# Inputs, output weights, values and mask of a latent attention's preparation rearranged

## The diff under test

Inputs of the preparation get fixed places in memory (some in the experts' stage's gaps), and their loads are issued within the experts' last pass; so are the statistics of tokens' first half and the scaling of the first two groups (steps 12, 14 and 15 of the last pass). The outputs' product moves from the preparation's end to its beginning. Values come from turning the latent tile kvT, not from a product of their own. Mask: its three steps are spread over the groups, and in the attention it is added on VectorE while the scores move from their bank to prob, not by a matmul into the bank; the maximum and the exponentials then read prob. The odd head's multiplication by the reciprocal goes from VectorE to GpSimd. ScalarE's turn of the even head's copy comes before the exponentials.

```diff
-        def act_pass(act, it, first=False):
+        def act_pass(act, it, first=False, last=False):
             for i in range(STEPS):
+                if last and i in (LAST_NORM + 2, LAST_NORM + 3):
+                    norm_scalar(act, li.norm, i - (LAST_NORM + 2), e.X, True)
...
+                        done = early_statistics(ve, e.stats, e.X, g, GROUPS - 1)
+                        if g == 1:
+                            li.norm.link(ve, done)
+                if last and i == LAST_NORM:
+                    norm_statistics(ve, li.norm, 0, e.X, LN_EPS, True)
...
+        def sp_latent(sp, i):
+            if i == 3:
+                sp.wait_ge(x_plus, BATCHES)
+                sp.dma_start(li.wo[:], ins["w_o2"]).then_inc(li.out_in, 16)
+            if i == 6:
+                sp.wait_ge(up_split, (PASSES - 1) * SLOTS)
+                sp.wait_ge(down_split, (PASSES - 1) * SLOTS)
+                sp.dma_start(li.ctxT[:], ins["ctxT"].rearrange("(k p) t -> p k t", p=P)).then_inc(li.ctx_in, 16)
+            if i == 9:
+                sp.wait_ge(cw_ready, 2)
+                sp.wait_ge(cwT_out, GROUPS)
+                sp.dma_start(li.uqT[:], ins["uqT"]).then_inc(li.absorb_in, 16)
+                sp.dma_start(li.uvT[:], ins["uvT"]).then_inc(li.out_in, 16)
+            if i == 11:
+                sp.dma_start(li.ukT[:], ins["ukT"]).then_inc(li.absorb_in, 16)
+                sp.dma_start(li.wkvc[:], ins["wkvc"]).then_inc(li.ctx_in, 16)
+                sp.dma_start(li.wkr[:], ins["wkr"]).then_inc(li.ctx_in, 16)
+                sp.dma_start(li.wdq[:], ins["wdq"]).then_inc(li.wdq_in, 16)
...
+        def pe_outputs(pe):
+            pe.wait_ge(li.out_in, 32)
+            for p in range(PAIRS):
+                for odd in range(2):
+                    mm = pe.matmul(wv_ps[p // 2][odd * KVC:(odd + 1) * KVC, (p % 2) * D:(p % 2 + 1) * D],
+                                   li.uvT[:, 2 * p + odd], li.wo[:, 2 * p + odd], start=True, stop=True)
+            mm.then_inc(wv_done, 1)
...
-        def pe_keys(pe, g):
-            pe.wait_ge(ctx_in, 48)
+        def pe_latent(pe, g):
             if g == 0:
+                pe.wait_ge(li.ctx_in, 48)
                 pe.wait_ge(a_lo, 4)
             else:
                 pe.wait_ge(key_out, 2 * g)
             for k in range(KT):
-                mm = pe.matmul(kvT_ps[:], wkvc[:, k], ctxT[:, k, columns(g)], start=(k == 0), stop=(k == KT - 1))
+                mm = pe.matmul(kvT_ps[:], li.wkvc[:, k], li.ctxT[:, k, columns(g)], start=(k == 0), stop=(k == KT - 1))
             mm.then_inc(kvT_done, 1)
+        def pe_keys(pe, g):
+            pe.wait_ge(kvT_sb, g + 1)
             if g > 0:
                 pe.wait_ge(val_out, g)
             for b in range(GROUP):
-                t = g * GROUP + b
-                for k in range(KT):
-                    mm = pe.matmul(kv_ps[:, b * KVC:(b + 1) * KVC], ctxT[:, k, t * P:(t + 1) * P],
-                                   wkvc[:, k, 0:KVC], start=(b == 0 and k == 0), stop=(k == KT - 1),
-                                   skip_group_check=True)
+                mm = pe.transpose(kv_ps[:, b * KVC:(b + 1) * KVC], kvT[0:KVC, b * P:(b + 1) * P], e.ident[0:KVC, 0:KVC])
             mm.then_inc(kv_done, 1)
-            pe.wait_ge(kvT_sb, g + 1)
             if g > 0:
                 pe.wait_ge(r2, g)
-            pe.matmul(kr_ps[0][:], wkr[:, 0], kvT[0:KVC, :], start=True, stop=True)
-            pe.matmul(kr_ps[1][:], wkr[:, 1], kvT[0:KVC, :], start=True, stop=True).then_inc(kr_done, 1)
-        def pe_outputs(pe):
-            pe.wait_ge(out_in, 32)
-            pe.wait_ge(key_out, 2 * GROUPS)
-            pe.wait_ge(val_out, GROUPS)
-            pe.wait_ge(r2, GROUPS)
-            for p in range(PAIRS):
-                for odd in range(2):
-                    mm = pe.matmul(wv_ps[p // 2][odd * KVC:(odd + 1) * KVC, (p % 2) * D:(p % 2 + 1) * D],
-                                   uvT[:, 2 * p + odd], wo[:, 2 * p + odd], start=True, stop=True)
-            mm.then_inc(wv_done, 1)
-        def act_keys(act, g):
+            pe.matmul(kr_ps[0][:], li.wkr[:, 0], kvT[0:KVC, :], start=True, stop=True)
+            pe.matmul(kr_ps[1][:], li.wkr[:, 1], kvT[0:KVC, :], start=True, stop=True).then_inc(kr_done, 1)
...
+        def act_latent(act, g):
             act.wait_ge(kvT_done, g + 1)
             if g > 0:
                 act.wait_ge(kr_done, g)
-            act.activation(kvT, kvT_ps[:], ACT.Copy).then_inc(kvT_sb, 1)
+            act.activation(kvT[:], kvT_ps[:], ACT.Copy).then_inc(kvT_sb, 1)
+        def act_keys(act, g):
...
+        def act_queries(act, g):
+            act.wait_ge(qc_done, g + 1)
+            act.activation(qc_hi[:, columns(g)], qc_ps[g % 2][0:QC, :], ACT.Copy).then_inc(qc_hid, 1)
...
+        def ve_mask(ve, n):
+            if n == 0:
+                ve.wait_ge(seg_in, 16)
+                ve.wait_ge(tab_in, 16)
+                ve.tensor_copy(segf[:], seg[:]).then_inc(mask_chain, 1)
+                ve.wait_ge(mask_chain, 1)
+                keys = z.tab[:, T_KEY].unsqueeze(1).broadcast_to([P, BATCHES, P])
+                ve.scalar_tensor_tensor(out=z.mask[:], in0=keys, scalar=LOOKBACK / 2,
+                                        in1=segf[:].unsqueeze(2).broadcast_to([P, BATCHES, P]),
+                                        op0=ALU.add, op1=ALU.subtract).then_inc(mask_chain, 1)
+            if n == 1:
+                ve.wait_ge(mask_chain, 2)
+                ve.tensor_single_scalar(z.mask[:].bitcast(I32), z.mask[:].bitcast(I32), 0x7FFFFFFF,
+                                        ALU.bitwise_and).then_inc(mask_chain, 1)
+            if n == 2:
+                ve.wait_ge(mask_chain, 3)
+                ve.tensor_scalar(z.mask[:], z.mask[:], LOOKBACK / 2, -1.0e30, ALU.is_gt, ALU.mult)
...
             def _(pe):
+                norm_tensor(pe, nrm, e.ident[:], 0)
+                pe_outputs(pe)
                 pe_absorb(pe)
-                norm_tensor(pe, nrm, e.ident[:], 0)
                 for g in range(GROUPS):
-                    pe_queries(pe, g)
-                    if g + 1 < GROUPS:
-                        norm_tensor(pe, nrm, e.ident[:], g + 1)
+                    if g == 0:
+                        pe_queries(pe, 0)
+                        norm_tensor(pe, nrm, e.ident[:], 1)
+                    pe_latent(pe, g)
+                    if 0 < g:
+                        pe_queries(pe, g)
+                        if g + 1 < GROUPS:
+                            norm_tensor(pe, nrm, e.ident[:], g + 1)
                     pe_keys(pe, g)
-                pe_outputs(pe)
...
             @block.scalar
             def _(act):
                 act.dma_start(seg[:], ins["seg"]).then_inc(seg_in, 16)
                 act.dma_start(z.tab[:], ins["tab"]).then_inc(tab_in, 16)
+                norm_high(act, nrm, 0, hT_hi)
+                act.wait_ge(wv_done, 1)
+                for i in range(4):
+                    act.activation(output_parts(z.wv_hi, i), wv_ps[i][:], ACT.Copy).then_inc(wv_hi, 1)
+                norm_scalar(act, nrm, 2, e.X, True)
                 act.wait_ge(absorbed, 1)
                 for half in range(2):
                     for odd in range(2):
                         out, src = absorbed_parts(z.wa_hi, half, odd)
                         act.activation(out, src, ACT.Copy).then_inc(a_hi, 1)
-                norm_scalar(act, nrm, 0, e.X, True)
-                norm_high(act, nrm, 0, hT_hi)
-                norm_scalar(act, nrm, 1, e.X, True)
+                act.wait_ge(rope_in, 32)
+                act.activation(z.wb_hi[:].rearrange("p h c -> p (h c)"), qrb[:].rearrange("p h c -> p (h c)"),
+                               ACT.Copy).then_inc(rope_hi, 1)
+                act_queries(act, 0)
+                norm_high(act, nrm, 1, hT_hi)
                 for g in range(GROUPS):
-                    act.wait_ge(qc_done, g + 1)
-                    act.activation(qc_hi[:, columns(g)], qc_ps[g % 2][0:QC, :], ACT.Copy).then_inc(qc_hid, 1)
-                    if g + 1 < GROUPS:
-                        norm_high(act, nrm, g + 1, hT_hi)
-                    if g + 2 < GROUPS:
-                        norm_scalar(act, nrm, g + 2, e.X, True)
+                    act_latent(act, g)
+                    if 0 < g:
+                        act_queries(act, g)
+                        if g + 1 < GROUPS:
+                            norm_high(act, nrm, g + 1, hT_hi)
                     act_keys(act, g)
-                act.wait_ge(wv_done, 1)
-                for i in range(4):
-                    act.activation(output_parts(z.wv_hi, i), wv_ps[i][:], ACT.Copy).then_inc(wv_hi, 1)
+                    if g == 0:
+                        norm_scalar(act, nrm, 3, e.X, True)
+                        for odd in range(2):
+                            high, low, src = rope_parts(odd)
+                            act.activation(high, src, ACT.Copy).then_inc(rope_hi, 1)
 
             @block.vector
```

(134 more changed lines are left out.)

60 lines of the change are left out of this document (33 added, 27 removed).

## The program it belongs to

```python
x = x + _L0_xattn_ref(_layernorm(x), ctx_2048, mask)
x = x + _L0_ffn_ref(_layernorm(x), ...)         # attention, then 16 experts (top 6) and a shared one
x = x + _L1_xattn_ref(_layernorm(x), ctx_2048, seg_id, ...)
x = x + _L1_ffn_ref(_layernorm(x), ...)

def _L1_xattn_ref(q, kv, seg_id, W_kvc, W_dq, W_uq, W_qr, W_uk, W_kr, W_uv, W_o):
    # H, HD = 16, 128; KVC, QC, R = 64, 96, 64; LOOKBACK = 8
    kv_c = kv @ W_kvc
    q_c = q @ W_dq
    q_nope, q_rope = q_c @ W_uq, _rope(q_c @ W_qr)
    k_nope, v, k_rope = kv_c @ W_uk, kv_c @ W_uv, _rope(kv_c @ W_kr)
    scores = (q_nope . k_nope + q_rope . k_rope) * scale
    good = (k_ids <= seg_id) & (k_ids >= seg_id - LOOKBACK)
    scores = jnp.where(good, scores, NEG)
    out = softmax(scores) @ v
    return out @ W_o
```

## The kernel as it stood

| | |
|---|---|
| time, median of 3 | 1578.81 us (1578.63 to 1581.08) |
| profiled execution | 1575.97 us, span 1574.2 us |
| TensorE busy, whole span | 1472.7 us, 94% |
| VectorE, ScalarE, GpSimd busy | 851.7, 670.9, 620.4 us |
| experts' last matmul ends | about 1025.7 us into the span |
| preparation's first matmul | 1034.0 us |
| attention's first matmul | 1089.5 us |
| last stage begins | about 1379 us |

### Profiler output for the unedited kernel

One profiled execution on the slowest core, in us unless ns is written; L12 is line 12 of the kernel. 1 busy time (PEld: TensorE's weight loads), 2 busy tenths in 40 slices (PEclk: granted clock), 3 DMA queues, 4 the chain that ended last, 5 costly groups with the idle time before them and its releaser, 6 DMA issues. The chain is left out here.

```text
span 1574.2 us, 25803 instructions
## 1 busy us (share of the span) xinstructions
PE 1472.7 (94%) x9468; PEld 1306.0 (83%) x9468; DVE 851.7 (54%) x1642; ACT 670.9 (43%) x1918; POOL 620.4 (39%) x494
## 2 busy tenths in 40 slices
PE   4899999999999979999999999968999999869997
PEld 3799999989999877888888888846898999858886
DVE  6744343434346756334334334465666667578885
ACT  4656454545454445222222222243555555544442
POOL 0133421421335422473727364341444444225553
PEclk9999999999999999999999999979999999989998
DMA  6202010010000012231322321150000000000000
GB/s 220 105 1 81 4 52 1 1 55 1 1 1 1 2 51 56 88 111 62 96 81 80 94 63 60 33 192 1 1 1 2 0 0 1 1 1 11 14 14 17
DMA packets 30982, 65.19 MB, mean 41 GB/s; under 512 B 4964, under 2 KB 11428, under 8 KB 29352
## 3 DMA queue, kind: packets, MB, share of 16 engines
q1 hardware_dynamic: 29224, 61.16, 12.3%
q10 hardware_dynamic: 1664, 2.76, 0.5%
HBM read 61.66 MB, written 2.24 MB: 41 GB/s over the span
## 5 line engine op out<-in xcount | busy, mean ns | idle before, releaser
L1239 POOL TENSOR_TENSOR in_lo<-inner,in_hi 128x512 fp32r<-128x512 f32 x100 | 129.3, 1293 | 237.9 <-ACT in_hi L1184 237.9
L1216 DVE TENSOR_TENSOR gated<-m_bank,spread_cw 128x512 f32<-128x512 f32 x100 | 69.1, 691 | 218.0 <-ACT m_bank L1179 214.4
L1179 ACT ACTIVATE m_bank<-m_bank 128x512 f32<-128x512 f32 x100 | 58.1, 582 | 299.9 <-PE m_bank L945 299.9
L721 POOL TENSOR_TENSOR b_prob<-b_prob,b_rec 128x512 f32<-128x512 f32 x64 | 66.6, 1041 | 252.9 <-DVE b_rec L684 252.9
L943 PE MATMUL m_bank<-m_hT_hi,m_hi 128*128 128x512 f32 x400 | 159.5, 399 | 0.6 <-DVE gated L1216 0.6
L945 PE MATMUL m_bank<-m_hT_hi,m_lo 128*128 128x512 f32 x400 | 158.7, 397 | 0.0
L944 PE MATMUL m_bank<-m_hT_lo,m_hi 128*128 128x512 f32 x400 | 158.6, 397 | 0.0
L619 ACT ACTIVATE b_prob<-b_prob,b_nmax 128x128 f32<-128x128 f32 x256 | 99.2, 389 | 79.4 <-DVE b_nmax L678 79.4
L1806 ACT ACTIVATE t_prob<-t_bank,t_nmax 128x128 f32<-128x128 f32 x256 | 90.3, 368 | 90.9 <-DVE t_nmax L1880 90.9
L945 PE MATMUL m_bank<-m_hi,in_lo 128*128 128x256 f32 x400 | 112.8, 282 | 0.0
L944 PE MATMUL m_bank<-m_lo,in_hi 128*128 128x256 f32 x400 | 112.3, 281 | 0.0
(11 more groups left out here) (322 smaller groups left out, 4364.2 us busy)
## 6 DMA issues: line engine op xcount, KB each, us to landing
spread_cw<-cw_rows SPq DMA_DIRECT2D x104, 128.0 KB, 2.9
w_raw<-in_w_attn SPq DMA_DIRECT2D x8, 1024.0 KB, 5.7
m_raw<-in_w_moe SPq DMA_DIRECT2D x20, 384.0 KB, 3.9
spread_cw<-cw_rows SPq DMA_DIRECT2D x16, 224.0 KB, 2.9
fw_raw<-in_w_ffn SPq DMA_DIRECT2D x1, 3072.0 KB, 10.0
spread_cw<-cw_rows SPq DMA_DIRECT2D x16, 192.0 KB, 2.8
spread_cw<-cw_rows SPq DMA_DIRECT2D x16, 160.0 KB, 2.6
X<-in_x SPq DMA_DIRECT2D x4, 512.0 KB, 12.5
```

Of the source, the lines that this page charges most:

```text
L721: pool.tensor_tensor(prob[:, h], prob[:, h], over_groups(rec[:, j % 2, h]), ALU.mult).then_inc(norm_done, 1)
L1179: act.activation(g_ps[i % 2][:], g_ps[i % 2][:], ACT.Silu).then_inc(silu_done, 1)
L1216: ve.tensor_tensor(gated[:, par], g_ps[par][:], spread_cw[:, j], ALU.mult).then_inc(gated_done, 1)
L1239: pool.tensor_tensor(in_lo[:, i % RING], inner[:, i % 2], in_hi[:, i % RING].bitcast(F32), ALU.subtract).then_inc(in_lod, 1)
```

## A guess before measuring

The prediction took TensorE as the attention's bound (busy 280 of 289.5 us) and said it sets little in the preparation. Its terms were 1578.8 - 17 (preparation) - 24 (attention) + 1 (last pass) = 1539 us, range 1529 to 1550.

## On the chip

Faster: a run takes 2.6% less time than it did.

| | before | after |
|---|---|---|
| time, median of 4 runs | 1579.27 us | 1538.66 us |
| lowest to highest | 1578.63 to 1581.08 | 1537.07 to 1541.60 |
| ratio, 95% interval | | 0.9743 [0.9723, 0.9763] |
| profiled execution, span | 1575.97, 1574.2 us | 1541.60, 1539.8 us |
| last residual add of the experts | 1025.7 | 1031.5 |

The change saves 40.6 us by the medians. The profiles differ by 34.4 us only: the after trace comes to the experts' last residual add 5.9 us later. 5.8 us of that are there already at the experts' first residual add (635.9 against 630.1 us), ahead of everything that the change touches; 3.7 us arise in the first 81 us, under another granted clock (0.83 against 0.91 from 20 to 40 us, 0.91 against 1.00 from 60 to 80). The eight traces of this study reach that add between 1025.7 and 1031.5 us.

A forecast was written before the change was run, and what follows sets the result against it.

The forecast's parts named there:

- The preparation was put at 17 us: Preparation: earlier queries 6 us, four groups 5 us and the end 6 us, together 17 us saved.
- TensorE start sooner: Start of the preparation: the queries start at about 1040.5 instead of 1046.6, 6 us earlier.
- smaller groups: Preparation's four groups: most of the values' product goes, 28 to 30 us for 34, 5 us off.
- a shorter end: End of the preparation: the outputs' 8.8 us shrink to about 3, 6 us saved.
- 5.4 us output weights, about as long again for the absorbed weights: Start of the preparation: durations on TensorE of the two products that run before the queries start.
- The turning ahead of them: Start of the preparation: 2 us of turning on TensorE before the output weights' product.
- The attention was put at 24 us: Attention: 20 us from the mask matmuls and 4 us from ScalarE's new order, 24 us saved.
- Two mask matmuls a step go, 0.62 us a step, 20 us over 32 steps: Attention on TensorE: each removed mask matmul shifts the next matmul by 0.31 us, 20 us saved in all.
- ScalarE's new order should take back a part of the gaps: 4 us: Attention: the turned tile is freed before the exponentials, taking back part of the short TensorE gaps, 4 us.
- In steps of 8 us both still fit.: Attention: VectorE with two more adds and GpSimd with the multiplication still fit, at about 200 and 157 us.
- The last pass: Experts' last pass: pays for statistics and six megabytes of loads, perhaps 1 us.
- The way to the slower side: Attention: two adds a step and their waits open on TensorE's path, 1.9 us a step, 61 us, about 1599; slower 0.03.

## Review

### Why the prediction came true, and where its terms missed

The time, 1538.7 us, is what was forecast (1539); its parts are not. The direction and both stretches in which the gain arises were right. Two errors, of 7.3 us one way and 8.5 the other, nearly cancel, and that the sum was met within 1 us is luck.

**The main cause.** The preparation gives 24.3 us and the attention 15.5 (distances in the traces), 39.8 of the 40.6 us. Most of the first is that the preparation's inputs are there when it begins: with all its loads issued at its beginning again, all else as changed, the kernel took 14.6 us more. With the attention alone put back (mask by matmul, odd head's multiplication on VectorE, old order on ScalarE), it took 21.2 us more (16.9 in the trace). The attention's gain needs two things at once, the mask away from TensorE and the even head's copy ahead of the exponentials on ScalarE; the steady step was 8.57 us with neither, 8.44 with the new order alone, 9.20 with the new mask alone (and the odd head on GpSimd) and 7.95 with both.

**The preparation was put at 17 us; it gave 24.3.** The forecast had TensorE start sooner, smaller groups and a shorter end. That was right, and sizes were off. The queries start 10.5 us after the last residual add, where it was 20.9: 10.4 earlier, where 6 were forecast. The step that failed is "5.4 us output weights, about as long again for the absorbed weights": those durations came from the trace before, taken there at a granted clock of 0.68 and 0.50, while in the changed kernel the clock stayed at 1.00, and they took 3.7 and 2.9 us. The turning ahead of them took 1.0 us where 2 were forecast; a wait of 1.2 us, for VectorE, ahead of the queries was not in the sum. The four groups gave 8.5 us (34.1 to 25.6) where 5 were forecast. Turning the latent tile instead of multiplying is a part of it: with the values' own product back the groups came every 7.8 us instead of 6.5, and the preparation took 4.8 us more by the trace, though the median of that kernel rose by only 2.3 us, within the scatter. The end gave 5.4 us, 6 were forecast.

**The attention was put at 24 us; it gave 15.5.** "Two mask matmuls a step go, 0.62 us a step, 20 us over 32 steps" is the mis-sized term. 0.31 us is the distance from a mask matmul's start to the next one, but what stands in its place is not free: from the step's first score to the turning it was 2.25 us and is 1.79, so both mask matmuls together were worth 0.46. With ScalarE's new order in both kernels (they differ in the mask and in the engine that multiplies the odd head), the steady step went from 8.44 to 7.95 us, and 12.2 us came from the 28 steps after the fill (0.49 each would be 13.7; the rest is waits where a group begins); 2.4 us were given back while the pipeline fills: there TensorE waits 1.2 us for the even head's multiplication and 1.9 us ahead of the first values' matmuls, where the other kernel waits 0.9 in all, since the way from scores to exponentials, two operations longer, lies open; and those matmuls take 3.5 us at a granted clock of 0.51 instead of 1.9 at 1.00. Net, 10.1 us in the trace and 8.7 by the medians. With the 6.8 us of the order these are the 16.9 of the attention put back; in comparison with before 1.4 of them are lost, ahead of the stage's first score, where the granted clock was lower than in the kernel before.

**"ScalarE's new order should take back a part of the gaps: 4 us" was right in direction and too small a role.** Alone, with the old mask, it made the kernel faster by 12.6 us by the medians (6.8 in the attention's distance; the other 5.7 are unexplained). With the new mask, it is what the gain stands on: with the old order back and all else as changed, the kernel took 1579.8 us against 1580.2 of before, a ratio of 1.0000. Steps were 9.20 us, with TensorE waiting about 1.2 us in each for the even head's copy, which stood behind exponentials that wait for the adds.

**"In steps of 8 us both still fit."** The forecast let VectorE and GpSimd take the adds and the odd head's multiplication without cost. That held for steady steps. It would not have held without the odd head's multiplication on GpSimd: with it on VectorE again the kernel took 7.2 us more (6.2 in the attention), nearly all of it in steps where VectorE has extra work (a copy of the values, the residual add, statistics).

**The last pass was charged 1 us and paid nothing.** From the experts' first residual add to their last, 395.6 us pass in both traces, although the statistics' chain and six megabytes of loads now lie in there.

**The way to the slower side** was that the two adds between scores and exponentials, with their waits, lie open on TensorE's path, 1.9 us a step and 61 us in all. It is what the old order on ScalarE brings in part: against the changed kernel 1.25 us a step, 40 us, so it was priced half as high again. The forecast did not see that the new order is what keeps this way closed.

### What to carry to other kernels

Where work is moved off the bounding engine and makes a chain longer, look at each in-order queue on that chain for short operations that stand behind the ones that will now be late, and put them ahead; here that swap of two lines decided whether the change gained 41 us or nothing. A duration on TensorE is read together with the granted clock of its own stretch, not by how long the wait ahead of it was: the same product took 5.4 us at 0.68 behind a wait of 1.5 us, 5.4 at 0.68 behind one of 9.3, and 3.7 at 1.00. The worth of a removed matmul is the change of the distance between its neighbours, here 0.46 us for two of them, not its own distance to the next, here 0.31 each. Where a forecast's sum comes true, compare its parts too: here they missed by 7.3 and 8.5 us.

### What the runs showed of the hardware

The same multiplication of 128x512 on VectorE took 1.05 us on average in the kernel before and 1.49 in the kernel that adds the mask on VectorE and keeps the multiplication there; single ones took 1.78:

```profile
L1935 DVE TENSOR_TENSOR t_prob<-t_prob,t_rec 128x512 f32<-128x512 f32 x32 | 47.6, 1487 | 1.1
```

```profile
1217.22 2.96 POOL L2011 TENSOR_TENSOR t_q<-t_q,t_rot 64x512 f32<-64x512 f32 x2 [0.17 <-POOL t_prob L2018]
1217.28 1.77 DVE L1935 TENSOR_TENSOR t_prob<-t_prob,t_rec 128x512 f32<-128x512 f32 x1
```

In the timeline the long ones overlap with GpSimd's additions, as in the two lines above. In both kernels those with no GpSimd instruction beside them took 0.69 us, so the 1.05 us are a stretched value too. The Trainium skill, Perfetto Trace Analysis, Optimizing Scalar/DVE Operations, says that GpSimd and VectorE share a read port of SBUF, "so offloading operations between those two might not help". The long multiplications agree with the shared port; the move to GpSimd did help here, by 6.2 us of the attention.

A run's early part scatters: the eight traces come to the experts' last residual add at 1025.7 to 1031.5 us, and the interval of the change's ratio is about 6 us wide. So a difference of 2.3 us between medians of four runs says nothing here, and distances inside the traces were needed.
